# Projections of an attention layer moved from 128x128 matmuls to pairs of 64x128 row tiles over six accumulator banks

## What was changed

The first group stays as it was, apart from how its code is written. From the second group on, each 128x128 matmul becomes two 64x128 matmuls, one on rows 0 to 63 of the operands and one on rows 64 to 127. They are issued for two fills side by side: the upper halves of one fill alternate with the lower halves of another, each into a bank of its own (`begin_two`, 24 small matmuls); later the same two fills get the halves that are missing, swapped (`end_two`). Two such pairs are interwoven, so four banks are in use. Two of the four are `work`; the other two are lent, by the scores for q1, k1, o2 and o3, and by the attention for q3, k3, v2 and v3. The fills wait in addition until the lender's data has been read (`masked`, `attn_done`), and an `end_two` waits until the first halves have been written (`half_done`). On VectorE and ScalarE the emptying of the fills moves to other places in the order. The last output projection is done in the same way, in two parts over the feature chunks.

```diff
-    STEADY = "q0 k0 q1 k1 q2 k2 q3 k3 v0 v1 v2 v3 o0 o1 o2 o3".split()
+    STEADY = {"q0": 0, "k0": 1, "q1": 2, "k1": 3, "q2": 0, "k2": 1, "q3": 4, "k3": 5,
+              "v0": 0, "v1": 1, "v2": 4, "v3": 5, "o0": 0, "o1": 1, "o2": 2, "o3": 3}
+    BANKS = 6
...
+        def bank_of(sec, f):
+            b = sec.bank(f)
+            return (work, score, av)[b // 2][:, b % 2, :]
...
+            def halves(sec, upper, lower, first, last, chunks=range(C)):
+
+                for c in chunks:
+                    if first and upper == "q0":
                         pe.wait_ge(x1T_low, (sec.g - 1) * C + c + 1)
...
+                    if first and upper == "o0":
                         pe.wait_ge(attn_done, (sec.g - 1) * C + c + 1)
...
+                    for a, b in TERMS:
+                        begin = first and c == 0 and (a, b) == TERMS[0]
+                        end = last and c == C - 1 and (a, b) == TERMS[-1]
+                        left, right = operands(sec, upper, c, a, b)
+                        top = nc.tensor.matmul(bank_of(sec, upper), left[0:HALF], right[0:HALF], start=begin, stop=end)
+                        left, right = operands(sec, lower, c, a, b)
+                        low = nc.tensor.matmul(bank_of(sec, lower), left[HALF:P], right[HALF:P], start=begin, stop=end)
+                if last:
+                    top.then_inc(full[sec.bank(upper)], 1)
+                    low.then_inc(full[sec.bank(lower)], 1)
+                else:
+                    top.then_inc(half_done, 1)
+                    low.then_inc(half_done, 1)
+
+            def begin_two(sec, f0, f1):
+
+                for f in (f0, f1):
+                    if sec.before(f) > 0:
+                        pe.wait_ge(emptied[sec.bank(f)], sec.before(f))
+                halves(sec, f0, f1, True, False)
+
+            def end_two(sec, f0, f1, quad, n):
+
+                pe.wait_ge(half_done, ((sec.g - 1) * 4 + quad) * 4 + 2 * n + 2)
+                halves(sec, f1, f0, False, True)
...
             def section(sec):
                 g = sec.g
-                project_T(sec, "q", 0)
-                project_T(sec, "k", 0)
-                project_T(sec, "q", 1)
-                project_T(sec, "k", 1)
+                begin_two(sec, "q0", "k0")
+                pe.wait_ge(masked, g * C)
+                begin_two(sec, "q1", "k1")
+                end_two(sec, "q0", "k0", 0, 0)
+                end_two(sec, "q1", "k1", 0, 1)
                 attend(g - 1, 1)
-                project_T(sec, "q", 2)
+                begin_two(sec, "q2", "k2")
                 scores(sec, 0)
-                project_T(sec, "k", 2)
-                project_T(sec, "q", 3)
+
+                pe.wait_ge(attn_done, g * C)
+                begin_two(sec, "q3", "k3")
+                end_two(sec, "q2", "k2", 1, 0)
                 if not sec.last:
                     first_layer(g + 1)
-                project_T(sec, "k", 3)
-                project_v(sec, 0)
+                end_two(sec, "q3", "k3", 1, 1)
+                begin_two(sec, "v0", "v1")
                 scores(sec, 1)
-                project_v(sec, 1)
-                project_v(sec, 2)
-                project_v(sec, 3)
+                begin_two(sec, "v2", "v3")
+                end_two(sec, "v0", "v1", 2, 0)
+                end_two(sec, "v2", "v3", 2, 1)
+                begin_two(sec, "o0", "o1")
...
+                pe.wait_ge(masked, g * C + C)
+                begin_two(sec, "o2", "o3")
+                end_two(sec, "o0", "o1", 3, 0)
+                end_two(sec, "o2", "o3", 3, 1)
```

More of the change, by code:

```diff
@@ L37, in cond_attention_kernel, with __init__ @@
     FIRST = ("wk0 q0 wk1 q1 wk2 q2 wk3 q3 wv0 k0 wv1 k1 wv2 k2 wv3 k3 wo0 v0 wo1 v1 wo2 v2 v3 wo3").split()
-    STEADY = "q0 k0 q1 k1 q2 k2 q3 k3 v0 v1 v2 v3 o0 o1 o2 o3".split()
-    EPILOGUE = "o0 o1 o2 o3".split()
+    STEADY = {"q0": 0, "k0": 1, "q1": 2, "k1": 3, "q2": 0, "k2": 1, "q3": 4, "k3": 5,
+              "v0": 0, "v1": 1, "v2": 4, "v3": 5, "o0": 0, "o1": 1, "o2": 2, "o3": 3}
+    BANKS = 6
     HIGHS = [f for f in PROLOGUE + FIRST if f[0] in "wt"]
     class Section:
[L46 to L50, removed]
+        def __init__(self, banks, start, g, groups=0, first=False, last=False):
+            self.banks, self.g, self.first, self.last = banks, g, first, last
+            self.count = {f: start[b] + list(banks.values())[:n].count(b)
+                          for n, (f, b) in enumerate(banks.items())}
+            self.more = {b: groups * list(STEADY.values()).count(b) for b in range(BANKS)}
@@ L52, in bank, with in_turn @@
         def bank(self, f):
-            return self.number[f] % BANKS
+            return self.banks[f]
         def before(self, f):
-            return self.more + self.number[f] // BANKS
+            return self.more[self.banks[f]] + self.count[f]
         def filled(self, f):
             return self.before(f) + 1
-    at_g1 = len(PROLOGUE) + len(FIRST)
-    prologue = Section(PROLOGUE, 0, None)
-    section_first = Section(FIRST, len(PROLOGUE), 0, first=True)
+    def in_turn(fills):
+        return {f: n % 2 for n, f in enumerate(fills)}
@@ L65, in steady @@
+    assert len(PROLOGUE) % 2 == 0 and len(FIRST) % 2 == 0
+    at_first = [len(PROLOGUE) // 2] * 2 + [0] * (BANKS - 2)
+    at_g1 = [(len(PROLOGUE) + len(FIRST)) // 2] * 2 + [0] * (BANKS - 2)
+    prologue = Section(in_turn(PROLOGUE), [0] * BANKS, None)
+    section_first = Section(in_turn(FIRST), at_first, 0, first=True)
     def steady(g):
-        return Section(STEADY, at_g1 - len(STEADY), g, per_group=len(STEADY))
-    section_last = Section(STEADY, at_g1 - len(STEADY), G - 1, per_group=len(STEADY), last=True)
@@ L69, in cond_attention_kernel @@
-    epilogue = Section(EPILOGUE, at_g1 + (G - 1) * len(STEADY), G)
+        return Section(STEADY, at_g1, g, groups=g - 1)
+    section_last = Section(STEADY, at_g1, G - 1, groups=G - 2, last=True)
+    epilogue = Section({f"o{p}": p for p in range(PAIRS)}, at_g1, G, groups=G - 1)
     def highs(f):
@@ L126, in attn @@
             return (x1T_h, x1T_l) if isinstance(g, int) and g == G - 1 else (attnT_h, attnT_l)
-        work = psum("work", [P, BANKS, 512])
+        work = psum("work", [P, 2, 512])
         score = psum("score", [P, R, 512])
         av = psum("av", [P, 2, 512])
+        def bank_of(sec, f):
+            b = sec.bank(f)
+            return (work, score, av)[b // 2][:, b % 2, :]
         full = [sem(f"full{b}") for b in range(BANKS)]
         emptied = [sem(f"emptied{b}") for b in range(BANKS)]
+        half_done = sem("half_done")
         high_done = sem("high_done")
@@ L244, in section @@
                 if sec.last:
-                    store(sec, g - 1, (gen - 1) % GENS, 0)
                     move_prob(g, 1)
-                    for p in range(1, PAIRS):
-                        store(sec, g - 1, (gen - 1) % GENS, p)
-                elif not sec.first:
+                if not sec.first:
                     for p in range(PAIRS):
@@ L321, in weight_high @@
                 act.wait_ge(full[sec.bank(f)], sec.filled(f))
-                copy(wT_h[k][:, j, :], work[:, sec.bank(f), :]).then_inc(high_done, 1)
+                copy(wT_h[k][:, j, :], bank_of(sec, f)).then_inc(high_done, 1)
             def x1T_high_0(p):
@@ L327, in x1T_high_0 @@
                 copy(x1T_h[:, :, p * P:(p + 1) * P],
-                     work[:, prologue.bank(f), :].rearrange("q (c t) -> q c t", c=C)).then_inc(high_done, 1)
+                     bank_of(prologue, f).rearrange("q (c t) -> q c t", c=C)).then_inc(high_done, 1)
             def x1_copy(g, gen, p):
@@ L344, in empty_to @@
                 act.wait_ge(full[sec.bank(f)], sec.filled(f))
-                copy(dst, work[:, sec.bank(f), :]).then_inc(emptied[sec.bank(f)], 1)
+                copy(dst, bank_of(sec, f)).then_inc(emptied[sec.bank(f)], 1)
             def k_copy(sec, c):
@@ L396, in section @@
                 attn_hi(g - 1, 3)
+                exp(g, 0)
                 k_copy(sec, 2)
-                exp(g, 0)
                 if not sec.last:
@@ L406, in section @@
                 k_copy(sec, 3)
-                for p in range(PAIRS - 1):
-                    v_copy(sec, p)
                 exp(g, 2)
+                v_copy(sec, 0)
+                v_copy(sec, 1)
+                exp(g, 3)
+                v_copy(sec, 2)
                 v_copy(sec, 3)
-                exp(g, 3)
                 if sec.last:
@@ L435, in weight_low @@
                 dve.wait_ge(high_done, highs(f))
-                nc.vector.tensor_tensor(wT_l[k][:, j, :], work[:, sec.bank(f), :],
+                nc.vector.tensor_tensor(wT_l[k][:, j, :], bank_of(sec, f),
                                         wT_h[k][:, j, :].bitcast(F32), ALU.subtract
@@ L443, in x1T_low_0 @@
                 nc.vector.tensor_tensor(x1T_l[:, :, p * P:(p + 1) * P],
[L444 removed]
+                                        bank_of(prologue, f).rearrange("q (c t) -> q c t", c=C),
```

(111 more changed lines are left out.)

18 lines of the change are left out of this document (1 added, 17 removed).

## What the kernel has to compute

```python
w = weights[conditions]                                  # 64 x 64 per sequence
x = x + jnp.einsum('bct,bcd->bdt', x, w)
q, k, v = (proj(x, W) for W in (Wq, Wk, Wv))             # x @ W.T, split into 16 heads
q = q * jnp.minimum(precision, 4.0)[:, None]
scores = jnp.einsum('bhqd,bhkd->bhqk', q, k) / np.sqrt(32)
attn = jax.nn.softmax(jnp.where(causal, scores, finfo.min), axis=-1)
out = jnp.einsum('bhqk,bhkd->bhqd', attn, v)
x = x + out.reshape(b, s, 512) @ Wo.T
```

## Baseline

| | before |
|---|---|
| median of 3 runs | 465.48 us (463.1 to 466.33) |
| the profiled execution's own time | 465.66 us |
| its span | 463.9 us |
| instructions | 13,610 |
| PE busy | 443.4 us, 96% of the span, 5,860 matmul records |
| PEld busy | 350.5 us, 76% |
| DVE busy | 281.2 us, 61% |
| ACT, POOL busy | 130.5 and 128.8 us, 28% each |
| granted TensorE clock, mean | 0.993 of full speed |
| chain that ended last | PE 79%, of it the q, k and v fills 49%, the output projection 18% |

### Profiler output for the unedited kernel

The page is one execution under the profiler, slowest core; times in us unless marked ns, Lnnn a source line. Parts: engine busy times, 40 slices in busy tenths (PEclk is TensorE's granted clock), DMA queues, the critical chain, the costliest instruction groups (busy, mean ns, idle before and its releaser), DMA issues.

```text
span 463.9 us, 13610 instructions
## 1 busy us (share of the span) xinstructions
PE 443.4 (96%) x5860; PEld 350.5 (76%) x5860; DVE 281.2 (61%) x345; ACT 130.5 (28%) x209; POOL 128.8 (28%) x77
## 2 busy tenths in 40 slices
PE   6699988999999999999999999999999999999997
PEld 6377666878887788878787688887887788888875
DVE  2342878388744877288752876457762877457742
ACT  3412534132411541123411423124401423112400
POOL 3000453044400641034400543015600543015600
PEclk9899998999999999999999999999999999999999
DMA  7750035202442043502453034601444024300232
GB/s 187 251 132 0 16 80 140 55 4 68 116 143 54 13 112 110 142 7 47 111 150 70 3 83 124 162 12 31 108 142 97 4 65 131 81 4 1 69 116 90
DMA packets 39289, 38.63 MB, mean 83 GB/s; under 512 B 8962, under 2 KB 25410, under 8 KB 39234
## 3 DMA queue, kind: packets, MB, share of 16 engines
q1 hardware_dynamic: 36706, 36.16, 29.4%
q10 hardware_dynamic: 2400, 1.57, 1.4%
q0 software_dynamic: 128, 0.07, 0.1%
HBM read 13.66 MB, written 8.39 MB: 48 GB/s over the span
## 4 chain that ended last, share of the span: by engine, by line
PE 79%; SPq 7%; DVE 6%; DMA 3%; issue 3%; ACT 1%; DVEq 0%
PE work L685 49%; PE work L717 18%; PE score L742 5%; PE av L757 4%; PE score L665 3%; SPq L205 2%; SPq L187 1%; DMA w_sb<-in_L_cond_weights_dram 1%; DVE prob L485 1%; DMA probT<-probT 1%; SPq L195 1%; SPq L194 1%; DVE rowmax L492 1%; DVE QT L477 1%; DVE rowsum L496 1%
## 5 line engine op out<-in xcount | busy, mean ns | idle before, releaser
L288 POOL TENSOR_TENSOR prob<-prob,rowmax 128x1024 f32<-128x1024 f32 x32 | 61.6, 1926 | 267.4 <-DVE rowmax L492 267.4
L293 POOL TENSOR_TENSOR prob<-prob,rowinv 128x1024 f32<-128x1024 f32 x32 | 62.8, 1965 | 38.6 <-DVE rowinv L498 38.6
L317 ACT ACTIVATE KT<-work 128x512 f32<-128x512 f32 x32 | 19.1, 598 | 128.0 <-PE work L685 128.0
L685 PE MATMUL work<-x1T_h,wqT_l 128*128 128x512 f32 x128 | 52.7, 412 | 1.1 <-DVE QT L477 1.0
L685 PE MATMUL work<-wvT_h,x1T_l 128*128 128x512 f32 x128 | 51.0, 398 | 2.0 <-DVE woT_l L436 1.4
L685 PE MATMUL work<-x1T_h,wkT_l 128*128 128x512 f32 x128 | 51.7, 404 | 1.1 <-DVE QT L477 0.4
L485 DVE TENSOR_TENSOR prob<-score,mask 128x1024 f32<-128x1024 f32 x32 | 39.0, 1219 | 21.3 <-PE score L742 21.3
L685 PE MATMUL work<-x1T_l,wqT_h 128*128 128x512 f32 x128 | 50.7, 396 | 0.0
L685 PE MATMUL work<-x1T_h,wqT_h 128*128 128x512 f32 x128 | 50.3, 393 | 0.0
L685 PE MATMUL work<-x1T_h,wkT_h 128*128 128x512 f32 x128 | 50.0, 390 | 0.0
L685 PE MATMUL work<-x1T_l,wkT_h 128*128 128x512 f32 x128 | 49.9, 390 | 0.0
(11 more groups left out here) (69 smaller groups left out, 656.6 us busy)
## 6 DMA issues: line engine op xcount, KB each, us to landing
probT<-probT SPq DMA_DIRECT2D x64, 128.0 KB, 2.3
out_dram<-x SPq DMA_DIRECT2D x32, 256.0 KB, 2.0
x_sb<-in_x_dram SPq DMA_DIRECT2D x30, 256.0 KB, 4.3
x1T<-turned_x SPq DMA_DIRECT2D x112, 64.0 KB
prob<-in_L_cond_Wq_dram ACTq DMA_DIRECT2D x4, 256.0 KB, 4.7
prob<-in_L_cond_Wk_dram SPq DMA_DIRECT2D x1, 1024.0 KB, 5.3
x<-in_L_cond_Wv_dram SPq DMA_DIRECT2D x1, 1024.0 KB, 8.4
x<-in_L_cond_Wo_dram SPq DMA_DIRECT2D x1, 1024.0 KB, 11.5
```

The lines of the kernel that those rows point to most:

```text
L288: nc.gpsimd.tensor_tensor(prob[:, c], prob[:, c], broadcast(rowmax, c), ALU.subtract).then_inc(shifted, 1)
L293: nc.gpsimd.tensor_tensor(prob[:, c], prob[:, c], broadcast(rowinv, c), ALU.mult).then_inc(normed, 1)
L317: return nc.scalar.activation(o, i, ACT.Copy)
L685: last = nc.tensor.matmul(bank, left[a](c), right[b](c), start=(n == 0), stop=(n == 3 * C - 1))
```

## On the chip

The edit cost 1.1% of the run time.

The changed kernel took 469.50 us (median of 6 runs, 467.79 to 471.53), the kernel before 464.42 us on the same chip (463.10 to 466.33). The ratio is 1.0106, with a 95% interval of 1.0074 to 1.0139: the change made the kernel about 1% slower.

A forecast was written before the change was run, and what follows sets the result against it. TensorE was taken to bound the kernel where the change acts; only the gap between matmuls could go, at most 18.9 us (to 447 us). A third of it, 6.3 us, was counted, giving 459 us, range 446 to 473.

The forecast's parts named there:

- a third of the gap comes back, 4.5 ns x 1,392 = 6.3 us: Projection matmuls: of the 13.6 ns gap per step, 4.5 ns is won back on 1,392 matmuls, 6.3 us in all.
- some 235 ns a pass for the first layer's four tiles: First layer: 16 matmuls in four 64x64 tiles take four rounds of 470 ns, about two passes each; no gain from tiling.
- these end some microseconds ahead of their fills; I put nothing down for them: Lent banks: added waits on masking and the attention low parts end before their fills need them; nothing put down.
- the wrong sign: Whole kernel: faster by over 1% given 0.43, within 1% 0.34, slower 0.23; the forecast was a gain.
- two loads of 128 columns per step fit: Projection weight loads: number doubles; at 188 ns recorded each, two per step just fit, if they overlap at all.
- The rival that put 13.6 ns more on every step, for 484 us: Projection: halves pay gaps in turn, or loads are exposed by as much; 484 us, no chance of its own (slower 0.23).

## Looking back

### Why the prediction was wrong

**The main cause.** The change made the kernel about 1% slower because it won no pace (pairs of 64x128 matmuls start every 226.8 ns, the 128x128 ones of before every 226.9 ns) and brought two costs. The first is waiting. The turned probabilities, which the second attention product of a group reads and a DMA brings, come later in the new order: TensorE waited 5.4 us for them in the changed kernel and 0.7 us before, counted after the first group. With the row tiles undone and the new order kept, the kernel was as slow (1.0110 of the kernel before); with the row tiles undone and the next group's loads issued early, so that TensorE no longer waited, it took 0.9989. The second cost goes with the row tiles: kept, and with the waits gone but for 0.6 us by the same early loads, they left the ratio at 1.0061. So in the changed kernel itself the waits account for under half of the loss. Each cost is shown by an experiment; how they share the 1% is not settled.

**The step that failed: "a third of the gap comes back, 4.5 ns x 1,392 = 6.3 us".** The forecast saw that a 512-column matmul starts every 226.9 ns where its columns alone would take 213.3 ns, and let tiles side by side win back a part of the gap. They won nothing: pairs of half-height matmuls start every 226.8 ns. So the term is nothing, not 6.3 us. The kernel before with each 512-column matmul made into two of 256 columns tells whose gap it is: it came once for each shorter matmul (120 ns a matmul, 20.3 us in all, one run), so it is a price of each matmul with its weight load and not of the columns. Two halves side by side start and load their weights together; that they therefore pay the gap at the same moment, and the pair pays it once as the whole matmul did, is the reading that fits. The forecast had the evidence in hand: it worked out some 235 ns a pass for the first layer's four tiles, wrote that this is no gain from tiling, and yet put a gain into its sum.

**The term put at nothing: "these end some microseconds ahead of their fills; I put nothing down for them".** This was said of the waits on the banks that the scores and the attention lend and on the half fills, and for these it holds: none of them shows among TensorE's waits from 85 us on. But the order of the ends was not looked at, and the forecast had no term for waits elsewhere. Two output fills that finish together leave VectorE two additions where there was one, and the last store, the next loads and the moves of the probabilities stand behind that on SyncE's queue, which issues in a fixed order and has little slack. The moves started 8.74 us after the first attention product's start, for 8.31 us before, in the group that was compared. TensorE came to the product that needs them 0.6 to 2.0 us too early in five groups; the kernel before waited 0.5 and 0.2 us in two. After the 2.0 us wait the granted clock was about half for some 3 us, which cost 1.4 us more. The time of 469.50 us lies inside the forecast range of 446 to 473 us only because that range was wide; the forecast 459 us had the wrong sign.

**Weight loads.** That two loads of 128 columns per step fit was right: each takes 184 ns on record, the two of a pair start together, and the step stayed at 226.8 ns. The rival that put 13.6 ns more on every step, for 484 us, did not happen either.

**What stays open.** That the row tiles still cost time once the waits are gone is shown (0.6% against the kernel before, 0.7% against the kernel before with the same early loads); the mechanism is not. It is not the pace of the pairs: with the early loads, six groups take 1.27 us more with row tiles than in the kernel before with the same loads (316.94 and 315.67 us), and one stall of 1.3 us makes up all of it. The changed kernel has two such stalls, 1.1 and 1.3 us, which no wait of the program explains. At the first (253.13 us) the program waits for the attention's low parts, but these had ended at 249.98 us. The second falls between the two halves of a single pair, where the program has no wait at all, as the timeline shows:

```profile
302.34 0.50 PE L711 MATMUL work<-x1T_h,wqT_l 64*128 64x512 f32 x1
304.17 0.50 PE L713 MATMUL work<-x1T_h,wkT_l 64*128 64x512 f32 x1 [1.33 <-issue]
```

With the probabilities first on SyncE's queue, which leaves TensorE's program as it is, both stalls came back at the same two places (1.2 and 1.5 us); with the loads early the first alone did (1.3 us). The kernel before has such stalls too: one in the middle of its last attention product, 0.9 us, which came back at the same place in both kernels that move its loads or its probabilities alone (0.8 and 1.1 us). So they are not a matter of row tiles as such. A supply of instructions that is too slow would fit: TensorE's program is longer by a quarter, and the instruction queue moved 57 blocks for 46. The Trainium skill, "Runtime: NRT & Kernel Launch", section "Instruction fetch mechanics", says that a sequencer fetches its code in blocks of 16 KiB while it runs, and that crossing a block is mostly hidden. The blocks agree with this trace (0.93 MB in 57 packets, 16 KB each); whether these stalls are crossings that are not hidden, no run here shows. Nor do the two costs add up: at full height the early loads, and with them the end of the waits, gave back 1.2% (1.0110 to 0.9989), with row tiles 0.45% (1.0106 to 1.0061), and in the kernel before, which hardly waited, 0.4% (to 0.9963, with an interval that reaches 1.0000). Why they overlap was not settled. The run with the output projection alone put back, whose waits fell to 1.8 us at a ratio of 1.0106, belongs to the same open question.

### What to carry to other kernels

Where a trial shows that the gap between matmuls comes once for each matmul with its weight load, splitting the rows into tiles leaves it where it was and doubles the matmuls; fewer or longer ones are what could win it back, which no run here tried. Before fills are paired, look at what ends last behind each of them: fills that end together bring their followers late, and a queue that issues in a fixed order hands a delay of half a microsecond on to whatever stands at its end. And when a wait is taken away by reordering such a queue, look where the delay has gone before reading the time.

### What the runs showed of the hardware

- A float32r matmul of 64 rows and 512 columns took as long as one of 128 rows (0.39 us recorded, 226.8 against 226.9 ns from start to start). The Trainium skill, "TensorE: Matmul & The Clock Gate", section "Why this matters for your kernels", says of 32 rows that one matmul takes the same time as with 128 rows, and that the gain is tiles that run at once. This trace agrees for 64 rows: same time, and both halves of a pair start within 10 ns of each other in 95 of 100 pairs. There was nothing to gain, since two such matmuls stood for each one of 128 rows.
- Halving the columns at the full clock gave 120 ns a matmul, not 113: about 13 ns came with each float32r matmul and its weight load, at 512 columns and at 256.
- In the stretch with a granted clock of 0.52 the pairs started every 426 ns (359.45 to 361.58 us, five steps), and 512 columns at the lower level of 1.2 GHz are 426.7 ns: the gap of 13 ns was not there.
- TensorE can stand still for over a microsecond between two matmuls of one pair without a wait in the program (1.33 us), and did so at the same place of its program in two kernels.
